# Layer norms whose reciprocal root is taken with tokens on partitions and spread by TensorE

## What was changed

Half the variance is now computed with tokens on partitions: the squares of a tile of 98 tokens are the stationary operand and one column of the mean matrix is the moving one, so a chunk gives 98 x 4 values in the bank. ScalarE adds the epsilon and doubles them into a small tile, GpSimd raises them to the power -0.5 in one pass of 98 x 4, and TensorE spreads the result back over the 128 partitions: for each tile, the column of roots, broadcast to 98 x 128, is the stationary operand and the 98 x 98 identity the moving one. ScalarE copies the bank to the tile that VectorE then multiplies with, once, with -1 or the negated gamma for the sign. The logarithm, the exponential, the squaring pass and both refinement passes are gone. In the wavefront the spread takes stages 5 and 9, where TensorE had no work; in the attention loop it stands in the turn after the variance.

```diff
             def variance(n, c):
                 pe.wait_ge(sq_ready[n], c + 1)
-                pe.matmul(bB[c][:, 0:CW], c_(C_MEAN, P), sq[:, c, :], start=True, stop=True).then_inc(var_mm[n], 1)
+                for t in range(TILES):
+                    last = pe.matmul(bB[c][0:PW, t:t + 1], sq[:, c, t * PW:(t + 1) * PW], c_(C_MEAN, 1), start=True, stop=True)
+                last.then_inc(var_mm[n], 1)
+
+            def spread(n, c):
+                pe.wait_ge(rtok_ready[n], c + 1)
+                for t in range(TILES):
+                    last = pe.matmul(bB[c][:, t * PW:(t + 1) * PW], rtok[:, n, c, t:t + 1].to_broadcast([PW, P]), c_(C_IDENT, PW, PW),
+                                     start=True, stop=True)
+                last.then_inc(spread_mm[n], 1)
...
             stages = (patch_product, spinors_coordinates, manifold, lambda c: centre(0, c, xenh[:, c, :], xenh_ready),
-                      lambda c: variance(0, c), None, tokenizer_out, lambda c: centre(1, c, h1[:, chunk[c]], h1_ready),
-                      lambda c: variance(1, c), None, queries_keys)
+                      lambda c: variance(0, c), lambda c: spread(0, c), tokenizer_out, lambda c: centre(1, c, h1[:, chunk[c]], h1_ready),
+                      lambda c: variance(1, c), lambda c: spread(1, c), queries_keys)
...
-                    attend(TILES * r + (FIRST + u), FIRST + u, (lambda: centre_out(r)) if u == 2 else None)
+                    attend(TILES * r + (FIRST + u), FIRST + u, {2: lambda: centre_out(r), 3: lambda: spread_out(r)}.get(u))
...
             def deviation(n, c):
                 act.wait_ge(var_mm[n], c + 1)
-                act.activation(logvar[:, c, :], bB[c][:, 0:CW], ACT.Ln, bias=c_(C_EPS, 1), scale=2.0).then_inc(logvar_ready[n], 1)
-                act.wait_ge(logvar_ready[n], c + 1)
-                act.activation(rstd[:, c, :], logvar[:, c, :], ACT.Exp, scale=-0.5).then_inc(rstd_ready[n], 1)
+                act.activation(vareps[:, n, c, :], bB[c][0:PW, 0:TILES], ACT.Identity, bias=c_(C_EPS, 1, PW), scale=2.0).then_inc(vareps_ready[n], 1)
+
+            def take_spread(n, c):
+                act.wait_ge(spread_mm[n], c + 1)
+                act.activation(rstd[:, c, :], bB[c][:, 0:CW], ACT.Identity).then_inc(rstd_ready[n], 1)
...
             def norm(n, c, out, gamma=None):
-                dve.wait_ge(rstd2_ready[n], c + 1)
-                dve.scalar_tensor_tensor(rstd2[:, c, :], bB[c][:, 0:CW], EPS / 2, rstd2[:, c, :], ALU.add, ALU.mult).then_inc(refine_step[n], 1)
-                dve.wait_ge(refine_step[n], 2 * c + 1)
-                dve.scalar_tensor_tensor(rstd[:, c, :], rstd2[:, c, :], -1.5, rstd[:, c, :], ALU.add, ALU.mult).then_inc(refine_step[n], 1)
-                dve.wait_ge(refine_step[n], 2 * c + 2)
...
+                dve.wait_ge(rstd_ready[n], c + 1)
...
+                dve.scalar_tensor_tensor(out, bA[c][:, 0:CW], -1.0 if gamma is None else gamma, rstd[:, c, :], ALU.mult, ALU.mult).then_inc(norm_ready[n], 1)
...
-            def square(n, c):
-                pool.wait_ge(rstd_ready[n], c + 1)
-                pool.tensor_tensor(rstd2[:, c, :], rstd[:, c, :], rstd[:, c, :], ALU.mult).then_inc(rstd2_ready[n], 1)
+            def root(n, c, slot):
+                pool.wait_ge(mhalf_ready, 1)
+                pool.wait_ge(vareps_ready[n], c + 1)
+                pool.tensor_tensor(rtok[:, n, slot, :], vareps[:, n, slot, :], mhalf[:, :], ALU.pow).then_inc(rtok_ready[n], 1)
...
             with pool.Fori(0, CH - 2) as r:
                 for u in range(TILES):
+                    if u == 2:
+                        root(2, r, 0)
                     fetch(TILES * r + (TILES + 3 + u), TILES + 3 + u)
```

More of the change, by code:

```diff
@@ L93, in build @@
         xmk = sq
-        logvar = sq
-        rstd2 = sq
         rstd = sb("rstd", [P, CH, CW])
@@ L103, in build @@
         qbias = sb("qbias", [P, 1])
+        gneg = sb("gneg", [P, 1])
+        mhalf = sb("mhalf", [PW, TILES])
+        vareps = sb("vareps", [PW, 3, CH, TILES])
+        rtok = sb("rtok", [PW, 3, CH, TILES])
         qT = xenh
@@ L176, in build @@
         var_mm = [sem(f"var_mm{n}") for n in range(3)]
-        logvar_ready = [sem(f"logvar_ready{n}") for n in range(3)]
-        rstd2_ready = [sem(f"rstd2_ready{n}") for n in range(3)]
-        refine_step = [sem(f"refine_step{n}") for n in range(3)]
+        vareps_ready = [sem(f"vareps_ready{n}") for n in range(3)]
+        rtok_ready = [sem(f"rtok_ready{n}") for n in range(3)]
+        spread_mm = [sem(f"spread_mm{n}") for n in range(3)]
+        gneg_ready, mhalf_ready = sem("gneg_ready"), sem("mhalf_ready")
         rstd_ready = [sem(f"rstd_ready{n}") for n in range(3)]
@@ L252, in build @@
                 ("gate_up", 0), ("attend", 18), ("project", 3), ("centre", 3), ("choose", 1), ("scale", 0), ("logits", 2),
-                ("variance", 3), ("sum", 0), ("gates", 0), ("scale", 1), ("norm", 3), ("upper", 3), ("gates", 1), ("logits", 3),
+                ("variance", 3), ("sum", 0), ("gates", 0), ("spread", 3), ("scale", 1), ("norm", 3), ("upper", 3), ("gates", 1), ("logits", 3),
                 ("choose", 2), ("admit", 0), ("choose", 3), ("gate_up", 1), ("scale", 2), ("scale", 3), ("hidden", 0), ("gates", 2),
@@ L463, in variance_out, with spread_out @@
                 pe.wait_ge(sq_ready[2], c + 1)
-                pe.matmul(b_var[:, 0:CW], c_(C_MEAN, P), sq[:, 0, :], start=True, stop=True).then_inc(var_mm[2], 1)
+                for t in range(TILES):
+                    last = pe.matmul(b_var[0:PW, t:t + 1], sq[:, 0, t * PW:(t + 1) * PW], c_(C_MEAN, 1), start=True, stop=True)
+                last.then_inc(var_mm[2], 1)
+            def spread_out(c):
+                pe.wait_ge(rtok_ready[2], c + 1)
+                for t in range(TILES):
+                    last = pe.matmul(b_var[:, t * PW:(t + 1) * PW], rtok[:, 2, 0, t:t + 1].to_broadcast([PW, P]), c_(C_IDENT, PW, PW),
+                                     start=True, stop=True)
+                last.then_inc(spread_mm[2], 1)
             def first_turn(n):
@@ L557, in start_sum @@
                 pe.matmul(b_sum[c][:, 0:CW], zeros[:, :], bandk[0:1, :], start=True, stop=True).then_inc(down_mm, 1)
-            between = {15: lambda: centre_out(2), 17: lambda: router_logits(1)}
+            between = {15: lambda: centre_out(2), 16: lambda: spread_out(2), 17: lambda: router_logits(1)}
             tail({"logits": router_logits, "attend": lambda n: attend(n, n, between.get(n)),
-                  "project": project_out, "centre": centre_out, "variance": variance_out, "gates": gates_by_expert,
+                  "project": project_out, "centre": centre_out, "variance": variance_out, "spread": spread_out, "gates": gates_by_expert,
                   "gate_up": shared_gate_up, "sum": start_sum})
@@ L619, in take_q @@
                 act.activation(qT[:, c, :], bA[c][:, 0:CW], ACT.Identity, bias=qbias[:, :], scale=1.0 / HD ** 0.5).then_inc(q_ready, 1)
-            stages = (None, take_spinco, take_manifold, lambda c: squares(0, c), lambda c: deviation(0, c), None, take_h1,
-                      lambda c: squares(1, c), lambda c: deviation(1, c), None, take_q)
+            stages = (None, take_spinco, take_manifold, lambda c: squares(0, c), lambda c: deviation(0, c), lambda c: take_spread(0, c), take_h1,
+                      lambda c: squares(1, c), lambda c: deviation(1, c), lambda c: take_spread(1, c), take_q)
             def split_gate_up(p, hs, first=False):
@@ L681, in deviation_out, with take_spread_out @@
                 act.wait_ge(var_mm[2], c + 1)
[L682 to L686, removed]
+                act.activation(vareps[:, 2, 0, :], b_var[0:PW, 0:TILES], ACT.Identity, bias=c_(C_EPS, 1, PW), scale=2.0).then_inc(vareps_ready[2], 1)
+            def take_spread_out(c):
+                act.wait_ge(spread_mm[2], c + 1)
+                act.activation(rstd[:, 0, :], b_var[:, 0:CW], ACT.Identity).then_inc(rstd_ready[2], 1)
             def upper_x(c):
@@ L702, in _ @@
                         act.wait_ge(proj_mm, r + 1)
-                    attend(TILES * r + (FIRST + u), FIRST + u, (lambda: squares_out(r)) if u == 2 else None)
+                    attend(TILES * r + (FIRST + u), FIRST + u, {2: lambda: squares_out(r), 3: lambda: take_spread_out(r)}.get(u))
                     if u == 2:
@@ L741, in last_turns @@
                     act.wait_ge(proj_mm, CH - 1)
-                attend(n, n, {15: lambda: squares_out(2), 17: lambda: take_logits(1)}.get(n))
+                attend(n, n, {15: lambda: squares_out(2), 16: lambda: take_spread_out(2), 17: lambda: take_logits(1)}.get(n))
             tail({"logits": take_logits, "attend": last_turns, "centre": squares_out, "choose": exponentials_logits,
-                  "variance": deviation_out, "upper": upper_x, "gates": take_gT,
+                  "variance": deviation_out, "spread": take_spread_out, "upper": upper_x, "gates": take_gT,
                   "hidden": shared_hidden})
```

(26 more changed lines are left out.)

## The program it belongs to

```python
h = tokenizer(x)                     # x_enh -> layer norm with gamma, beta -> @ W_out + b_out
h = h + attention(layernorm(h))      # 8 heads, band mask, softmax
h = h + experts(layernorm(h))        # router over 64 experts, top 6, shared experts beside them

# each layer norm, over the 128 features:
mu = mean(x); var = mean(square(x - mu))
y = (x - mu) * rsqrt(var + 1e-5)     # the tokenizer's: * ln_gamma + ln_beta
```

## The kernel as it stood

| | |
|---|---|
| median of 3 executions | 359.85 us (359.68 to 360.19) |
| profiled execution, its own time | 358.9 us |
| span of its records | 357.1 us |
| mean granted TensorE clock | 0.98 of full speed |
| busy over the span: TensorE matmul, weight load | 325.7, 274.3 us |
| busy: VectorE, ScalarE, GpSimd | 236.8, 207.7, 265.3 us |
| chain that ended last, by engine | GpSimd 29%, TensorE 19%, issue 18%, VectorE 13%, ScalarE 10% |

### Its profile

How to read it: one execution, slowest core, us unless ns; L and a number is a source line. 1 busy time by engine, 2 the same in 40 slices (tenths; PEclk the granted TensorE clock), 3 DMA queues, 4 the chain that set the end, 5 groups by cost and what they waited for, 6 DMA issues and landing times.

```text
span 357.1 us, 7184 instructions
## 1 busy us (share of the span) xinstructions
PE 325.7 (91%) x1862; PEld 274.3 (77%) x1862; DVE 236.8 (66%) x472; ACT 207.7 (58%) x488; POOL 265.3 (74%) x296
## 2 busy tenths in 40 slices
PE   3999878988888759899999999999999999999994
PEld 2543436766656548799999999999999999999992
DVE  0224788767756897666766766676676677667665
ACT  1117765775774455565666666566566656656662
POOL 2000358987663456799999999999999999999992
PEclk9999999999999759999999999999999999999999
DMA  8930000010000015895655655756645646546102
GB/s 301 383 98 2 0 0 2 2 45 0 2 2 0 1 40 148 217 223 135 170 149 140 179 128 145 182 120 156 175 119 169 166 122 178 148 133 179 45 0 90
DMA packets 15596, 40.12 MB, mean 112 GB/s; under 512 B 2136, under 2 KB 11360, under 8 KB 15584
## 3 DMA queue, kind: packets, MB, share of 16 engines
q1 hardware_dynamic: 15584, 39.98, 41.1%
HBM read 38.76 MB, written 1.20 MB: 112 GB/s over the span
## 4 chain that ended last, share of the span: by engine, by line
POOL 29%; PE 19%; issue 18%; DVE 13%; ACT 10%; DMA 3%; SPq 3%; POOLq 2%; ACTq 1%; DVEq 1%
POOL hid L1049 23%; DVE prod L908 5%; POOL wl L1007 4%; ACT act_g L726 4%; PE bank L345 3%; DMA pat<-patches 3%; SPq L315 2%; PE bank L410 2%; PE bank L441 2%; PE bank L419 2%; ACT wh L634 2%; PE bank L430 1%; PE bank L464 1%; PE bank L376 1%; DVE rstd L803 1%
## 5 line engine op out<-in xcount | busy, mean ns | idle before, releaser
L1049 POOL TENSOR_TENSOR hid<-prod,pat 128x392 f32<-128x392 f32 x128 | 145.8, 1159 | 14.5 <-DVE prod L908 12.9
L914 DVE TENSOR_TENSOR hidl<-hid,hidh 128x392 fp32r<-128x392 f32 x132 | 92.4, 700 | 64.0 <-ACT hidh L732 64.0
L732 ACT ACTIVATE hidh<-hid 128x392 fp32r<-128x392 f32 x132 | 69.5, 526 | 69.1 <-POOL hid L1049 68.9
L523 PE MATMUL bank<-x2h,wh 128*128 128x392 f32 x264 | 94.1, 357 | 0.7 <-ACT logits L710 0.5
L525 PE MATMUL bank<-x2h,wl 128*128 128x392 f32 x264 | 91.1, 345 | 0.0
L524 PE MATMUL bank<-x2l,wh 128*128 128x392 f32 x264 | 91.0, 345 | 0.0
L908 DVE TENSOR_TENSOR prod<-bank,act_g 128x392 f32<-128x392 f32 x132 | 73.4, 556 | 2.6 <-ACT act_g L726 2.4
L726 ACT ACTIVATE act_g<-bank 128x392 f32<-128x392 f32 x132 | 64.6, 489 | 15.2 <-PE bank L525 12.8
L523 PEld LDWEIGHTS bank<-x2h,wh 128*128 128x128 f32 x264 | 50.3, 191 | 5.3 <-issue 0.7
L524 PEld LDWEIGHTS bank<-x2l,wh 128*128 128x128 f32 x264 | 50.6, 192 | 0.0
L525 PEld LDWEIGHTS bank<-x2h,wl 128*128 128x128 f32 x264 | 50.4, 191 | 0.0
(11 more groups left out here) (125 smaller groups left out, 408.4 us busy)
## 6 DMA issues: line engine op xcount, KB each, us to landing
pat<-gate_scratch SPq DMA_DIRECT2D x60, 392.0 KB, 5.2
wraw<-experts SPq DMA_DIRECT2D x33, 192.0 KB, 2.4
pat<-patches SPq DMA_DIRECT2D x3, 1176.0 KB, 11.9
pat<-gate_scratch SPq DMA_DIRECT2D x16, 98.0 KB, 2.8
pat<-patches SPq DMA_DIRECT2D x2, 588.0 KB, 4.7
out<-xman SPq DMA_DIRECT2D x4, 196.0 KB, 2.1
wts<-weights SPq DMA_DIRECT2D x1, 691.0 KB, 6.5
cst<-consts SPq DMA_DIRECT2D x1, 520.5 KB, 6.7
```

Of the source, the lines that this page charges most:

```text
L523: pe.matmul(b[:, 0:CW], wh[:, hs, a:a + P], x2h[:, c, :], start=True, stop=False)
L732: act.activation(hidh[:, c, :], hid[:, c % 2, :], ACT.Copy).then_inc(hidh_ready, 1)
L914: dve.tensor_tensor(hidl[:, c, :], hid[:, c % 2, :], hidh[:, c, :].bitcast(F32), ALU.subtract).then_inc(hidl_ready, 1)
L1049: pool.tensor_tensor(hid[:, c % 2, :], prod[:, c % 2, :], gate, ALU.mult).then_inc(hid_ready, 1)
```

## On the chip

The kernel now needs 3.4% more time.

| | before | after |
|---|---|---|
| median (range) | 359.76 us (359.07 to 360.19, 4 executions) | 374.75 us (369.42 to 376.87, 4 executions) |
| ratio to before, 95% interval | | 1.0336 (1.0221 to 1.0451) |
| span of the profiled execution | 357.1 us | 375.1 us |
| its mean granted TensorE clock | 0.98 | 0.924 |

The four executions of the changed kernel lie far apart and go by their clock: 369.42 us at 0.945, 374.14 at 0.935, 375.37 at 0.927, 376.87 at 0.924.

A forecast was written before the change was run, and what follows sets the result against it. It took TensorE as the fullest engine in the wavefront and attention loop. +2.5 us (wavefront) - 0.7 (VectorE's return) + 0.5 (attention) gave about +2.3 us, or 362.2 us; range 360.2 to 364.6 us, slower 0.75.

The forecast's parts named there:

- The failed step: Wavefront: TensorE becomes continuous from 35 us on, so the last queries and keys start about 2 to 3 us later.
- that term: Wavefront: one-column variances and spreads for eight norm chunks add 6 to 8 us to TensorE, which has 3.65 us idle.
- VectorE's relief: Each norm loses two VectorE passes of 0.57 us; VectorE, no longer behind, returns perhaps 0.7 us when attention starts.
- 2.5 us less 0.7: Wavefront: +2.5 us from TensorE's added products, less 0.7 us that VectorE returns at the start of attention.
- Zero to 0.3 us per chunk: Attention loop: each norm adds about 1 us to TensorE, takes 1.15 us from VectorE; net loss 0.5 us in all.
- within 0.3 us: Tail, before the router: the last chunk's norm comes out within 0.3 us.
- untouched: Expert part, after the router: the change does not affect it.
- a norm's latency unchanged: One norm's latency stays about the same: two hand-overs and the spread replace two root passes and two refinements.
- shortened: Norms: the change shortens the GpSimd pass; no size given.
- The strongest way to the other side: VectorE paces wavefront and first attention turns; its 9.3 us less shortens them, giving 358.5 us; chance of faster 0.14.

## Review

### Why the forecast of a small loss met a large one

The change took 374.75 us against 359.76. The main cause of the 15 us is that, in this kernel, TensorE's granted clock falls to half where the norms' full-width variance, 392 columns streamed, is replaced by four one-column products. With those products widened to 98 equal columns and nothing else altered the kernel took 361.44 us, 13.3 us less, at a mean clock of 0.969 to 0.975 instead of 0.924 to 0.945. The figures by stage below are from one profiled execution of each kernel; that of the change is its slowest (376.87 us, the fastest took 369.42), so they show where the loss arises and, for the clock, its upper end.

- **The direction was right, the size was not.** The forecast was 362.2 us, from 360.2 to 364.6. With the clock held, at 98 columns, the kernel comes out at 361.44 us: the forecast describes that kernel, not this one.
- **The failed step: TensorE "becomes continuous from 35 us on, and the last queries and keys start about 2 to 3 us later".** It did become continuous, but the last key product started 10.1 us later, counted from the first patch products. The forecast priced the variances at 0.84 us and the spreads at 0.65 to 0.85 us, from rows at full clock, 6 to 8 us more for eight chunks, and never asked whether the clock would stay. At full clock that term had its size, as two errors cancel: the variance took 0.61 us, less than the 0.66 it replaces and not 0.1 to 0.2 more, the spread up to 0.97, together 7.4 us more for eight chunks. But from 35 to 52 us the two cost 1.17 and 1.87 us, and the centring and the other full products beside them, which the change did not touch, 1.36 instead of 0.66. The wavefront, from its first patch products to its last key product, took 53.10 us, where it took 42.96 before and 44.83 with 98 columns: 1.9 us are the added work and 8.3 us the clock. With the third norm put back as before and the wavefront left changed the kernel took 369.71 us, so about two thirds of the loss arise here.
- **VectorE's relief is real, but no longer on the path.** In the wavefront the added products (8 x 1.58 us in place of 8 x 0.66) cost only 1.9 us at full clock. Before, VectorE's refinement stood on the chain of waits there (1.22 us for its second pass in one place); with 98 columns VectorE's work from 32 to 56 us went from 18.98 to 7.73 us and the chain is TensorE's alone. The forecast of 2.5 us less 0.7 for this had that size.
- **"Zero to 0.3 us per chunk" in attention, 0.5 in all.** At full clock the stretch to chunk 2's projection took 55.23 us against 55.36 before, nothing lost. In the change it took 59.29. With 98 columns in the wavefront alone it took 59.33, and with the third norm put back as before 55.59: the 4 us belong to the third norm's own one-column products, not to an aftermath of the wavefront. With 98 columns in the wavefront alone the kernel took 367.29 us, 5.9 more than with 98 columns everywhere; its executions go from 362.96 to 368.96 us with the clock, so this part of the loss varies.
- **The last chunk's norm "within 0.3 us", the expert part "untouched".** From chunk 2's projection on the change lost 2.7 us, 0.4 us with 98 columns. The forecast had a norm's latency unchanged; from the last variance to VectorE's product behind it the kernel before took 3.86 us, the one with 98 columns 4.36 at full clock, the change 5.26. The tail's products ran at half clock from 117 to 158 us, but for a few microseconds around 132, and so into the first experts; before, they did so from 121 to 135 us.
- **The GpSimd pass was not "shortened".** The power on 98x4 values took 1.01 us, the square on 128x392 values, which it replaces in the wavefront, 0.84 to 1.00 us. In the tail, where ScalarE did the square before (0.53 us), the power stands on the chain of waits with 1.02 us.
- **The strongest way to the other side, that VectorE paces the wavefront and its relief brings 358.5 us, did not come.** With the clock held, at 98 columns, TensorE is recorded busy for 24.00 of 24 us there.

What the clock went by can be read only in part. The Trainium skill says in "TensorE: Matmul & The Clock Gate", part 1, that the default state is throttled and that activity releases it. Recorded busy time does not stand for that activity here: the change had 2.00 of 2 us in each stretch of the wavefront while the clock was 0.50, and the kernel before had as little as 1.01 of 2 us there, at 1.00. Putting back streamed columns in the same places brought it to 1.00. In the kernel before, one-column products added beside the full variance left the wavefront's clock at 1.00 in the profiled execution (365.26 us, mean clock 0.957 to 0.977), though in that execution, the one at 0.957, it fell to 0.50 at 110.7 us, behind a third norm's variance, where before it held until 121; and four products of the spread's form added there left the mean clock at 0.971 to 0.976, as before (367.51 us, all of it work). So in the wavefront it is the replacement of the full variance, not the mere presence of small products or of their weight loads, that cost the clock; in that one profile of the third norm a fall followed even beside the full variance. Why the low stretch was longer or shorter from one execution to the next (0.924 to 0.945) stays open.

### What to carry to other kernels

A matmul that is made narrower can cost more than the one it replaces: read the granted clock of the stretch in a first run of the change, even where the engine looks fully busy, and try the same products with more columns. Where a product's time is that of its weight load, more equal columns can be nearly free; here 98 columns instead of one cost 0.08 us per group and gave back 13.3 us. If every product in a stretch, also untouched ones, takes twice its time and the granted clock reads 0.50, as here, the cause is the clock and not the new work.

### What the runs showed of the hardware

- TensorE's clock went from 1.00 to 0.50 with the engine recorded busy all the time. At 0.50 a centring product took 1.36 us instead of 0.66, a group of four one-column products 1.17 instead of 0.61.
- Four float32 products with 128x98 weights and moving operands of 98 columns took 0.69 us, with a moving operand of one column 0.61. The Trainium skill, "TensorE: Matmul & The Clock Gate", section "LDWEIGHTS (loading the stationary operand)", puts a load at the columns divided by 1.2, in ns; for 98 columns that is an estimate of 82 ns, or 0.65 us for the eight loads that the profile records per group. At full clock the trace agrees within a tenth; at half clock the same group took 1.17 us.
- GpSimd's power on 98x4 values took 1.01 us, no less than a square of 128x392 values there (0.84 to 1.00 us).
- Twelve added groups of four products of the spread's form, 0.87 us each, on the path from the squares to the root in the kernel before, cost 8.0 of their 10.4 us; 7.4 us added to TensorE in the wavefront of the changed kernel, where VectorE passes went away for it, cost 1.9 us at full clock.
